# Attention scores of a batch in two parts: two of four head groups issued one step ahead

**Trace summary.** One profiled execution on the slowest core, in us unless ns is written; L12 is line 12 of the kernel. 1 busy time (PEld: TensorE's weight loads), 2 busy tenths in 40 slices (PEclk: granted clock), 3 DMA queues, 4 the chain that ended last, 5 costly groups with the idle time before them and its releaser, 6 DMA issues. The chain is left out here.

```text
span 1164.9 us, 30918 instructions
## 1 busy us (share of the span) xinstructions
PE 837.6 (72%) x9978; PEld 608.2 (52%) x9978; DVE 716.8 (62%) x2326; ACT 541.7 (47%) x1814; POOL 564.0 (48%) x920
## 2 busy tenths in 40 slices
PE   0887877787877358853999999999921169765660
PEld 0665665566655136642777777777610137654450
DVE  2577778877778663322688888888758855331010
ACT  0676656666656101212787777777710024222220
POOL 3333223223221246746667777777200067777776
PEclk9999889989989559986999999999955569888885
DMA  4111111111111304303212222222000023333333
GB/s 124 62 44 60 45 62 45 56 60 45 56 59 42 93 8 123 109 20 89 70 47 70 69 67 67 71 70 70 16 24 0 21 59 78 60 62 61 63 33 29
DMA packets 64374, 67.27 MB, mean 58 GB/s; under 512 B 23934, under 2 KB 50924, under 8 KB 64290
## 3 DMA queue, kind: packets, MB, share of 16 engines
q1 hardware_dynamic: 50466, 56.53, 15.3%
q0 software_dynamic: 13824, 9.66, 5.8%
HBM read 44.06 MB, written 27.39 MB: 61 GB/s over the span
## 5 line engine op out<-in xcount | busy, mean ns | idle before, releaser
L525 ACT ACTIVATE P<-bank,mx 128x120 f32<-128x120 f32 x1024 | 285.1, 407 | 2.4 <-DVE mx L689 1.4
L430 PE MATMUL bank<-ident,P 128*120 128x128 f32 x1024 | 168.4, 289 | 13.7 <-ACT P L525 12.9
L689 DVE TENSOR_REDUCE mx<-bank 128x4 f32<-128x480 f32 x256 | 150.3, 683 | 29.2 <-PE bank L417 28.7
L589 POOL TENSOR_SCALAR rs<-mv 128x1 f32<-128x1 f32 x128 | 28.0, 218 | 251.3 <-DVE mv L671 249.1
L430 PEld LDWEIGHTS bank<-ident,P 128*120 128x120 f32 x1024 | 118.2, 146 | 51.7 <-issue 31.1
L1415 POOL DMA_INDIRECT out<-y,add_token x64 | 102.8, 1606 | 23.4 <-issue 21.6
L446 PE MATMUL bank<-PT,Vb 120*32 120x128 f32 x2048 | 108.3, 284 | 0.1
L446 PE MATMUL bank<-PT,headcols 120*32 120x128 f32 x2048 | 105.7, 278 | 0.0
L407 PE MATMUL bank<-bp,identb 128*128 128x480 bf16 x384 | 99.0, 368 | 0.0
L543 ACT ACTIVATE xnT<-bank 128x128 f32<-128x128 f32 x64 | 17.8, 278 | 155.8 <-PE bank L387 106.7
L1375 ACT ACTIVATE xgT<-bank 128x512 f32<-128x512 f32 x16 | 9.3, 596 | 166.8 <-PE bank L1321 166.8
(11 more groups left out here) (223 smaller groups left out, 1934.0 us busy)
## 6 DMA issues: line engine op xcount, KB each, us to landing
choice_rows<-zeros SPq DMA_DIRECT2D x32, 384.0 KB, 2.4
yrows<-choice_rows SPq DMA_DIRECT2D x32, 384.0 KB, 3.0
w<-in_w13T SPq DMA_DIRECT2D x8, 704.0 KB, 4.1
token_rows<-payload SPq DMA_DIRECT2D x32, 128.0 KB, 1.7
ctx<-in_ctxT SPq DMA_DIRECT2D x64, 60.0 KB, 2.2
w<-in_w2T SPq DMA_DIRECT2D x8, 352.0 KB
token_rows<-payload SPq DMA_DIRECT2D x32, 68.0 KB, 1.6
X<-in_x SPq DMA_DIRECT2D x8, 256.0 KB
```

Source lines behind the costliest of these rows:

```text
L430: mm = nc.tensor.transpose(TB[r % 2][0:KV, S * j:S * j + S], t.P[:, r, j, :], t.ident[:])
L525: e = nc.scalar.activation(t.P[:, r, j, :], heads(SC[r])[:, j, :], ACT.Exp, bias=t.mx[:, G * r + j:G * r + j + 1], scale=-1.0)
L689: ve.tensor_reduce(t.mx[:, G * r:G * r + G], heads(SC[r]), AX.X, ALU.min).then_inc(ev.mins, 1)
```

**Old kernel.**

- time, median of 3 runs: 1166.44 us
- time of the profiled execution: 1166.58 us
- its span: 1164.9 us
- mean granted TensorE clock: 0.871
- TensorE busy: 837.6 us (72%)
- VectorE busy: 716.8 us (62%)
- ScalarE busy: 541.7 us (47%)
- GpSimd busy: 564.0 us (48%)

**Task.**

```python
# layer 0 (mask), layer 1 (additive bias, head scales); B=32, S=128, KV=120, H=16, DK=8
q, k, v = layernorm(x) @ wq.T, ctx @ wk.T, ctx @ wv.T      # split into 16 heads
scores  = einsum('bhqd,bhkd->bhqk', q, k) / sqrt(8)
scores  = where(mask, scores, NEG)       # layer 0;  scores + bias in layer 1
attn    = softmax(scores, axis=-1)
x = x + tanh(g_xattn) * (einsum('bhqk,bhkd->bhqd', attn, v) @ wo.T)
x = x + tanh(g_ffn) * experts(layernorm(x))   # router: softmax of x_normed @ gate_w.T
```

**Patch.** The scores of a batch are made in two calls. Groups 0 and 1 (EARLY) are made at the end of the step ahead, behind the bias of group 2 and ahead of the values of groups 0 and 1 of the current batch; groups 2 and 3 (LATE) stay at the head of the step. The minima of groups 0 and 1 move to the end of VectorE's step ahead, behind norm1. The number and shapes of the matmuls and minima are the same, and so is the arithmetic.

```diff
--- before.py
+++ after.py
@@ -319,6 +319,7 @@
     pv_ps, sum_ps, o_ps = PV[:, 0:S], PV[:, S:2 * S], PV[:, 2 * S:2 * S + D]
     attn_gate = t.gate[:, 2 * L:2 * L + 1]
     ffn_gate = t.gate[:, 1:2]
+    EARLY, LATE = (0, 1), (2, 3)
 
     def used(eng, event, value):
 
@@ -407,12 +408,12 @@
                     nc.tensor.matmul(heads(SC[r]), t.identb[:], part.unsqueeze(1).broadcast_to([S, G, KV]),
                                      start=(x == 0), stop=False)
 
-            def scores(b, u):
+            def scores(b, u, groups):
 
                 Apart.wait(pe, ev.q_heads, b + 1)
                 Apart.wait(pe, ev.k_kept, b + 1)
                 for j in range(G):
-                    for r in range(G):
+                    for r in groups:
                         rows = slice(32 * r, 32 * r + 32)
                         mm = nc.tensor.matmul(heads(SC[r])[:, j, :], t.Qm[rows, u, j, :], t.Kf[rows, u, :],
                                               start=False, stop=(j == G - 1))
@@ -457,7 +458,7 @@
                 here, before, after = on(i, 0), on(i, -1), on(i, 1)
                 if here is not None:
                     biases(here, u, 3)
-                    scores(here, u)
+                    scores(here, u, LATE)
                 if on(i, 1) is not None:
                     used(pe, ev.v_kept, on(i, 1) + 1)
                 if on(i, -4) is not None:
@@ -489,6 +490,7 @@
                     turn(here, 2)
                 if after is not None:
                     biases(after, w, 2)
+                    scores(after, w, EARLY)
                 if here is not None:
                     values(here, k, 0)
                     values(here, k, 1)
@@ -758,13 +760,13 @@
 
             def step(i, k):
                 u, w = k % 2, (k + 1) % 2
-                here, before = on(i, 0), on(i, -1)
+                here, before, after = on(i, 0), on(i, -1), on(i, 1)
                 s0 = None if on(i, 3) is None else Steps(dve, ev.v0, 1, on(i, 3))
                 s1 = None if before is None else Steps(dve, ev.v1, 2 if L == 0 else 3, before)
                 s3 = None if on(i, -3) is None else Steps(dve, ev.v3, 1, on(i, -3))
                 s4 = None if on(i, -4) is None else Steps(dve, ev.v4, 9 if L == 0 else 2, on(i, -4))
                 if here is not None:
-                    for r in range(G):
+                    for r in LATE:
                         head_min(here, r)
                 if s3 is not None:
                     router_max(on(i, -3), w, s3)
@@ -784,6 +786,9 @@
                     (router0 if L == 0 else router1)(on(i, -4), u, k, s4)
                 if s0 is not None:
                     norm1(on(i, 3), w, s0)
+                if after is not None:
+                    for r in EARLY:
+                        head_min(after, r)
                 for c in (s0, s1, s3, s4):
                     if c is not None:
                         c.end()
```

**Estimate beforehand.** TensorE was taken to bound the second loop, the ring of TensorE and VectorE the first. Second loop +19 us, first loop 0, clock -3 us: +16 us, giving 1182 us, range 1168 to 1197 us.

**Outcome.** The edit cost 2.1% of the run time.

The changed kernel takes 1192.4 us (median of 8 runs, 1189.6 to 1193.9) against 1167.22 us: a ratio of 1.0208 with a 95% interval of 1.0192 to 1.0223, some 25 us slower.

A forecast was written before the change was run, and what follows sets the result against it.

The forecast's parts named there:

- two terms: Second attention loop: 19 us more from added TensorE work; first loop: 3 us off for a clock that may rise.
- the price of the split: TensorE, per batch: sixteen rounds of score passes instead of eight, at 0.11 us each, estimated as 0.85 us more.
- What the second loop swallows: Second loop: the 0.17 us wait for xn and little else absorbs added work, leaving 0.6 us net, times 32: 19 us.
- the prediction's zero: First loop: the added 0.85 us of TensorE fits into the 2.04 us wait before xn, so it costs 0.
- The strongest other side: First loop at full clock gains about 10 us, second loses only some 8: about 1164 us; no chance of its own.

**Why the prediction was right in direction and range and wrong in two terms.**

The forecast was 1182 us (1168 to 1197), slower with a chance of 0.79; 1192.4 us was measured. Its direction and its main idea held: in the second attention loop TensorE has hardly any slack, and score matmuls that share the array in twos instead of fours keep it longer. Two terms were mis-sized, in opposite directions.

**The main cause.** The kernel is slower because splitting the scores into two runs of half width costs TensorE about 1.0 us per step, and the second attention loop, where TensorE is busy 40.00 of 40 us, passes it all on: 292.4 to 325.5 us, 33.1 us or 1.07 us per step. This has two halves, which runs took apart. The first is the width: with the 32 score passes made in pairs of row groups but in one run at their old place, that run took 1.71 us instead of 1.17, and the loop 309.1 us, 16.7 us more. The second is the extra run: with the bias matmuls of one group, which use the full array, between the two halves, still at the old place, each half took 1.15 us and the loop 328.2 us. From 309.1 to the 325.5 us of the change it is another 16.4 us. The Trainium skill, TensorEngine Tiling (Array Packing), section Key Properties, says that a change of the tiling mode drains TensorE. This trace agrees in that two halves of 1.15 us take longer than one run of pairs, 1.71 us; that the cost is a drain and not another fixed cost of a run is not shown.

**The step that failed: the price of the split.** The score passes go through TensorE in rounds, one pass of each row group side by side. The prediction divided the 1.17 us of the four-wide run, less 0.3 us, by its eight rounds, got 0.11 us a round, and forecast 0.85 us more of TensorE for eight rounds more. Runs of three widths show 1.17, 1.71 and 2.79 us for 8, 16 and 32 rounds: 0.07 us a round and a fixed 0.63 us a run. So the eight rounds cost 0.54 us, and the fixed part of the second run, which the prediction left out, about as much again (2 x 1.15 - 1.71 = 0.59 us). The 0.85 us was thus as near to these 1.1 us as it was partly by luck, since it priced the rounds too high and the second run at nothing. Only runs of other widths could give both prices, but the fixed part could be suspected from the trace before: the weight loads of the scores stand idle 22.9 us ahead of 64 runs, 0.36 us each.

**What the second loop swallows.** The prediction took 0.25 us off per step, for the wait for xn (the normalised input that VectorE makes) and a little more, and arrived at 0.6 us and 19 us in all. Of the 1.16 us from the start of the scores to the transposes before, only 0.08 us was slack, if eight rounds keep the array 1.08 us as they do in a half. The rest of the 9.45 us step is TensorE's own work, or waits that travel with it: the output projection waits 0.34 us for its input where it waited 0.35 us before.

**The first loop: no cost in its steady steps, and a gain of the clock.** The prediction said that the added work fits into the wait of 2.04 us for xn, and took 3 us off for a clock that might rise. In the steady steps both are true: at full clock a step, from one maximum of the router's logits to the next, is 10.62 us before and after. The gain was far larger than 3 us. From batch 5 on (first of its minima) to the last batch the minima take 285.6 us before (79.96 to 365.56) and 270.8 us after (83.94 to 354.78), 14.8 us less, because 12 steps of more than 11 us, each with a stretch at about half clock, are gone. The first five steps, in which TensorE does not wait for xn at all, became slower: from the first minimum of batch 0 to the first of batch 5 it is 47.2 us after (36.74 to 83.94) against 42.0 us before (37.94 to 79.96). This takes back 5.2 us, which the prediction's zero had missed. The loop as a whole is 9.5 us shorter.

**That this gain is the clock's.** With five useless matmuls behind the scores of each step of the first loop, and nothing else changed, the kernel took 1157.1 us against 1171.0 beside it; the clock from 60 to 350 us was 1.00 instead of 0.93, and from batch 5 on the minima took 270.8 us (85.30 to 356.15), the same as with the change. With the change in the first loop alone the kernel took 1160.8 against 1170.0 us. The Trainium skill, TensorE: Matmul & The Clock Gate, section What's actually happening, says that the throttled state is the default and that activity releases it. This trace agrees: the clock went to half (1.2 GHz) behind a wait of 2.04 us and back to 2.4 GHz while TensorE was busy, and from 60 to 350 us it stayed at 2.4 GHz in the changed kernel and with the useless matmuls, where the waits were at most 1.15 us.

**The strongest other side.** It was said that at full clock in the first loop (worth 10 us) and with some 8 us lost in the second the time would be 1164 us. Its first half came true, with 9.5 us. Its second did not: the second loop lost 33.1 us, and early minima had little to give it, since there they already started 0.27 us behind the normalising:

```profile
699.32 2.35 DVE L689 TENSOR_REDUCE mx<-bank 128x4 f32<-128x480 f32 x4 [0.27 <-PE bank L417]
```

With the two halves made in one step the second loop took 328.2 us, with one of them a step ahead 325.5 us, so the earlier place is worth at most 2.7 us. Moving the minima in the program and not the scores changed nothing: the ratio was 1.0009 (0.9993 to 1.0025).

**The sum.** -9.5 and +33.1 us in the loops and -1.5 us in the rest give +22.1 us between the two profiled spans; the medians differ by 25 us. The forecast of +16 had -3 and +19: the time fell inside the range, with errors of 6.5 and 14.1 us of which the smaller cancelled part of the larger. That part is luck.

**What stays open.** What exactly makes the clock fall is not settled. With the scores made in pairs of row groups at their old place the wait for xn was still 1.51 us and the clock 0.92. With two halves in one step the wait was as short as 0.84 us, and yet the clock fell in four steps, to 0.59 from 186 to 188 us. With the change in the first loop alone it fell in two steps, though the code of that loop was that of the changed kernel, where it never fell from 60 to 350 us. With the groups made one after the other the wait was only 0.38 us in one step, behind a score run of 2.79 us in which one row group worked at a time, and yet the clock fell to 0.50 right behind (144 to 146 us). So the length of the wait is not the whole of it, and the gain in the first loop can differ from one execution to another.

**What to carry to other kernels.**

Matmuls that share the array by row groups should be kept in one run of full width where TensorE sets the pace: here each run cost 0.63 us whatever its rounds, and half the width cost 0.54 us more, so a split into two runs of half width doubled the scores' time (1.17 to 2 x 1.15 us) with no more arithmetic. Before work is moved to "an earlier place", ask whether the engine that is to start earlier was waiting: in the second loop VectorE's minima already started 0.27 us behind norm1, so there was next to nothing to win. Judge loops one by one, since the same edit lost 33 us in one loop and won 9.5 us in the other; keeping it in the first loop alone was 0.7% faster than before.

**What was not expected of the hardware.**

- The time of a run of 32-row score matmuls went by its rounds and not by its passes: 8 rounds took 1.17 us with 32 passes and 1.15 us with 16. Four groups side by side were only 2.79 / 1.17 = 2.4 times as fast as one, since the 0.63 us of a run stays; without it they were four times as fast (2.16 against 0.54 us). The Trainium skill, TensorE: Matmul & The Clock Gate, section Measured speedup vs the span model, has 3.07 times for four row tiles with 512 columns. With the 120 columns of this kernel it was the measured 2.4; no run here has 512.
- Behind a TensorE wait of about 2 us, which most steps of 10.62 us have, the clock fell to about half (0.53 and 0.62 of full in the 2 us rows from 256 to 260 us) in 12 of 25 steps. About 1 us of useless matmuls per step removed these stretches and made the whole kernel 1.2% faster.
